# Routing spread over the shared stage's steps, shared weights formed in 11 pieces, attention sums in 12 rounds a head

## The diff under test

Routing is no phase of its own any more: its stages stand between steps 14 and 29 of the shared stage on VectorE, its tiles lie in the area in which the weights were loaded. The shared weights come in 11 pieces, one for each hidden tile (gate, up and down columns together); the first two are loaded before the projection's last iteration, each of the others in the first block, where ScalarE makes the high part after a step's silu, and GpSimd the low part (VectorE for the first piece). The shared stage begins with the block that was projected last, whose tokens stay in SBUF, and its loops are unrolled. GpSimd's scatter of tokens to slots begins when routing has ended. In attention GpSimd adds some sums of pairs once more, two to one, so that a block needs 4 or 8 tiles for its sums; `at_both` has 16 buffers instead of 8.

```diff
+                for f in range(RAW_SLOTS):
+                    load_shared(sp, t, kept, f)
...
+def sum_tiles(j):
+    n = 2 * j + 2
+    tiles = -(-n // (2 * TB)) * TB
+    fours = n - tiles if n > tiles else 0
+    return [(2 * i, 2 * i + 1) for i in range(fours)] + [(p,) for p in range(2 * fours, n)]
...
+        if p0 == 0:
+            unsummed.extend(enumerate(sum_tiles(u % NB)))
+        for waiting in range(first, first + n):
+            values_of[waiting] = n_v
+        sums = []
+        while unsummed and max(p for _, tile in unsummed[:TB] for p in tile) < p0 + n:
+            sums += unsummed[:TB]
+            del unsummed[:TB]
+        for _, tile in sums:
+            for p in tile:
+                sums_of[first - p0 + p] = n_v
+        plan.append(("burst", u, n_v, first, p0, n, tuple(sums)))
...
-                            wait_taken(act, pair)
+                        if b % 2 == 0 and pair >= P_SLOTS:
+                            act.wait_ge(v_done, values_of[pair - P_SLOTS] + 1)
+                            if pair - P_SLOTS in added:
+                                act.wait_ge(both_done, added[pair - P_SLOTS][0])
...
-                        s = pair % P_SLOTS
+                        pair, p = b // 2, kt // 2
+                        s, d = pair % P_SLOTS, pair % Q_SLOTS
                         if u % NB == 0:
                             continue
                         pool.wait_ge(b_free, b + 1)
-                        wait_taken(pool, pair)
-                        pool.tensor_tensor(both[:, s, c0:], ex[:, s, 0, c0:], ex[:, s, 1, c0:],
+                        if pair >= Q_SLOTS and pair - Q_SLOTS in added:
+                            pool.wait_ge(v_done, sums_of[pair - Q_SLOTS] + 1)
+                        pool.tensor_tensor(both[:, d, c0:], ex[:, s, 0, c0:], ex[:, s, 1, c0:],
                                            ALU.add).then_inc(both_done, 1)
+                        if added[pair][1] > added[pair][0]:
+                            pool.wait_ge(both_done, added[pair][0])
+                            one = (pair - 1) % Q_SLOTS
+                            pool.tensor_tensor(both[:, one, c0:], both[:, one, c0:], both[:, d, c0:],
+                                               ALU.add).then_inc(both_done, 1)
...
-                        for p in range(p0 + n - sums, p0 + n):
-                            s, y = (pair + p - p0) % P_SLOTS, p % TB
+                        for i, tile in sums:
+                            one, y = pair - p0 + tile[0], i % TB
                             if j > 0:
-                                c0 = first_column(j, 2 * p)
-                                mm = pe.matmul(ps_s[y * HD:(y + 1) * HD, c0:], ones[:, :], both[:, s, c0:],
-                                               start=p < TB, stop=p >= 2 * j + 2 - TB)
+                                c0 = first_column(j, 2 * tile[0])
+                                mm = pe.matmul(ps_s[y * HD:(y + 1) * HD, c0:], ones[:, :], both[:, one % Q_SLOTS, c0:],
+                                               start=i < TB, stop=i >= len(sum_tiles(j)) - TB)
...
-def routing_phase(nc, t, kept):
...
+def shared_phase(nc, t, kept):
 
 
     ctx, sb, ps, sem = open_scope(nc)
+    FC = FS // P
+    N = NB * FC
+    ORDER = (NB - 1, *range(NB - 1))
     WHOLE = [P, NT, E]
+    RAW = 2 * D + D
+    CUTS = RAW // D
...
+                load_tokens(1)
+                sp.dma_start(base[:, :], base_rows[ORDER[0]]).then_inc(base_loaded, 16)
+                for f in range(RAW_SLOTS, FC):
+                    if f == RAW_SLOTS:
+                        sp.wait_ge(first_lo, 1)
+                    else:
+                        sp.wait_ge(raw_lo, CUTS * (f - RAW_SLOTS))
+                    load_shared(sp, t, kept, f)
+                    if f == RAW_SLOTS:
+                        sp.dma_start(experts[:, :], t["experts"].partition_broadcast(P)).then_inc(consts, 16)
+                        sp.dma_start(upper_f[:, :], t["upper"]).then_inc(consts, 16)
+                        sp.wait_ge(zeros_done, 1)
+                        sp.dma_start(t["slot_token"].rearrange("(p n) a -> p (n a)", p=P), empty[:, :]).then_inc(table_clear, 16)
...
+                for i in range(NB):
+                    if i + 2 < NB:
+                        sp.wait_ge(h_done, (i + 1) * FC)
+                        load_tokens(i + 2)
+                    sp.wait_ge(y_taken, (i + 1) * TB)
+                    sp.dma_start(base_rows[ORDER[i]], base[:, :]).then_inc(stored, 16)
+                    sp.wait_ge(stored, 16 * (i + 1))
+                    if i + 1 < NB:
+                        sp.dma_start(base[:, :], base_rows[ORDER[i + 1]]).then_inc(base_loaded, 16)
...
+                for f in range(1, FC):
+                    pool.wait_ge(raw_hi, f + 1)
+                    for c in range(CUTS):
+                        cols = slice(c * D, (c + 1) * D)
+                        pool.tensor_tensor(w[:, 1, f, cols], raw[:, f % RAW_SLOTS, cols], as_f32(w[:, 0, f, cols]),
+                                           ALU.subtract).then_inc(raw_lo, 1)
+                pool.wait_ge(token_set, 1)
+                pool.wait_ge(table_clear, 16)
+                pool.wait_ge(routed, 1)
...
+                def high(f):
+                    act.wait_ge(raw_loaded[f % RAW_SLOTS], 48 * (f // RAW_SLOTS + 1))
+                    act.activation(w[:, 0, f], raw[:, f % RAW_SLOTS], ACT.Copy).then_inc(raw_hi, 1)
+                for f in range(RAW_SLOTS):
+                    high(f)
+                act.activation(kept["shared_gate"][:, :], kept["logits"][:, :, E], ACT.Sigmoid).then_inc(gates_ready, 1)
+                for n in range(N):
+                    act.wait_ge(h_done, n + 1)
+                    if n >= 1:
+                        act.wait_ge(hid_done, n)
+                    act.activation(gate[:, :], ps_h[n % 2][:, 0], ACT.Silu).then_inc(gate_done, 1)
+                    if n + RAW_SLOTS < FC:
+                        high(n + RAW_SLOTS)
+                    if n == ROUTE_AT:
+                        act.wait_ge(probs_ready, 1)
+                        act.activation(probs, work, ACT.Exp).then_inc(exp_done, 1)
...
+                def routing(stage):
+                    if stage == 0:
+                        dve.wait_ge(raw_lo, CUTS * (FC - 1))
+                        dve.wait_ge(consts, 32)
+                        link(dve.tensor_copy(upper[:, :], upper_f[:, :]))
+                        link(dve.memset(ones_b[:, :], 1.0))
+                        link(dve.tensor_reduce(one[:, :], logits, AX.X, ALU.max))
+                        dve.tensor_tensor(work, logits, per_tile(one[:, :]), ALU.subtract).then_inc(probs_ready, 1)
...
+                    if 2 <= stage < 6:
+                        for i in range((stage - 2) * NT // 4, (stage - 1) * NT // 4):
+                            link(dve.max(best[:, i], probs[:, i]))
+                            dve.max_index(best_at[:, i], best[:, i], probs[:, i]).then_inc(found, 1)
+                    if stage == 6:
+                        dve.wait_ge(found, NT)
+                        link(dve.tensor_copy(at_f[:, :, :], best_at))
+                        picked(0, mask_b)
+                        counted(1)
...
+                    if 11 <= stage < 11 + TOPK:
+                        k = stage - 11
+                        picked(k, chosen)
+                        link(dve.tensor_tensor(work, place_sb, chosen, ALU.mult))
+                        link(dve.tensor_reduce(place[:, k], work, AX.X, ALU.add))
...
+                dve.wait_ge(raw_hi, 1)
+                dve.tensor_tensor(w[:, 1, 0], raw[:, 0], as_f32(w[:, 0, 0]), ALU.subtract).then_inc(first_lo, 1)
+                hidden(0)
+                for n in range(N):
+                    if n + 1 < N:
+                        hidden(n + 1)
+                    if n % FC == FC - 1:
+                        take(n // FC)
+                    if 0 <= n + 1 - ROUTE_AT <= 11 + TOPK:
+                        routing(n + 1 - ROUTE_AT)
...
+                        pe.wait_ge(f_loaded[i % 2], 16 * ((i + 1) // 2))
+                    if n == 0:
+                        pe.wait_ge(first_lo, 1)
+                    elif n < FC:
+                        pe.wait_ge(raw_lo, CUTS * f)
+                    if n >= 2:
+                        pe.wait_ge(hid_done, n - 1)
+                    if n == PLACE_AT + 2:
+                        pe.wait_ge(place_taken, 1)
...
+def load_shared(sp, t, kept, f):
+    raw, done = kept["shared_raw"][:, f % RAW_SLOTS], kept[f"raw_loaded{f % RAW_SLOTS}"]
+    for g, name in enumerate(("sw_gate", "sw_up")):
+        sp.dma_start(raw[:, g * D:(g + 1) * D].rearrange("p (c n) -> p c n", n=P),
+                     t[name].rearrange("(c p) n -> p c n", p=P)[:, :, f * P:(f + 1) * P]).then_inc(done, 16)
+    sp.dma_start(raw[:, 2 * D:], t["sw_down"][f * P:(f + 1) * P, :]).then_inc(done, 16)
...
-            routing_phase(nc, t, kept)
```

(206 more changed lines are left out.)

210 lines of the change are left out of this document (72 added, 138 removed).

## What the kernel has to compute

```python
xn = layernorm(x)
# attention: 16 heads of 32, causal, ALiBi bias
scores = q @ k.T / sqrt(32) + slopes * (k_pos - q_pos)     # -inf above the diagonal
att = softmax(scores) @ v @ wo + bo
# feed-forward: rms norm, router, shared expert
f = w_norm * xn * rsqrt(mean(xn * xn) + 1e-6)
w_topk, sel = top_k(softmax(f @ w_router), 4)              # 32 experts, at most 256 tokens each
sh = sigmoid(f @ w_shared_gate) * ((silu(f @ sw_gate) * (f @ sw_up)) @ sw_down)   # 1408 wide
routed = sum of w_topk * expert(f) over the chosen experts, in the order of the tokens' places
out = x + att + xn + routed + sh
```

## The kernel as it stood

| what | us |
|---|---|
| median of 3 runs | 4136.28 |
| the profiled execution, its span | 4138.65, 4136.9 |
| TensorE busy in the span | 3854.3 (93%) |
| VectorE, ScalarE, GpSimd busy | 2452.7, 1766.3, 1994.5 |
| TensorE busy from 400 to 500 us | 8.07 of 100 |
| TensorE busy from 500 to 900 us (shared stage) | 399.96 of 400 |
| TensorE busy from 2000 to 3400 us (attention) | 1383.37 of 1400 |
| GpSimd busy from 2000 to 3400 us | 839.76 of 1400 |
| attention, by the windows | about 1300 to 3540 |

### Its profile

How to read it: one execution, slowest core, us unless ns; L and a number is a source line. 1 busy time by engine, 2 the same in 40 slices (tenths; PEclk the granted TensorE clock), 3 DMA queues, 4 the chain that set the end, 5 groups by cost and what they waited for, 6 DMA issues and landing times. The chain is left out here.

```text
span 4136.9 us, 65840 instructions
## 1 busy us (share of the span) xinstructions
PE 3854.3 (93%) x23012; PEld 2412.2 (58%) x23012; DVE 2452.7 (59%) x4402; ACT 1766.3 (43%) x3188; POOL 1994.5 (48%) x2047
## 2 busy tenths in 40 slices
PE   5998299999976999999999999999999999889998
PEld 4766188888863444444444444444444444579998
DVE  6775622222235667667676676776676666356665
ACT  1110200000002555555555555555555555346664
POOL 4452555400002665565566555655655565315554
PEclk9999599999997999999999999999999999999999
DMA  4666411111103011111111110111111110378887
GB/s 165 246 223 236 134 42 42 41 42 44 44 31 86 11 37 28 32 31 33 28 31 36 29 32 27 37 28 32 31 33 31 29 36 5 135 232 225 228 231 170
DMA packets 228892, 332.11 MB, mean 80 GB/s; under 512 B 40704, under 2 KB 124032, under 8 KB 226560
## 3 DMA queue, kind: packets, MB, share of 16 engines
q1 hardware_dynamic: 197296, 273.22, 20.3%
q0 software_dynamic: 18432, 33.67, 4.6%
q10 hardware_dynamic: 12896, 21.70, 1.6%
HBM read 210.33 MB, written 118.16 MB: 79 GB/s over the span
## 5 line engine op out<-in xcount | busy, mean ns | idle before, releaser
L769 POOL TENSOR_TENSOR at_both<-at_ex 128x512 f32<-128x512 f32 x1120 | 1363.6, 1233 | 963.7 <-ACT at_ex L735 960.8
L791 DVE TENSOR_REDUCE at_part_max<-at_ps_a 128x1 f32<-128x512 f32 (+3 forms) x2304 | 1358.5, 638 | 566.4 <-PE at_ps_a L900 501.5
L735 ACT ACTIVATE at_ex<-at_ps_b 128x512 f32<-128x512 f32 (+1 forms) x2304 | 1206.7, 586 | 811.2 <-PE at_ps_b L922 535.8
L900 PE MATMUL at_ps_a<-at_k,at_q 98*128 98x512 f32 (+3 forms) x2304 | 948.0, 413 | 62.9 <-DVE at_max_row L808 31.4
L922 PE MATMUL at_ps_b<-at_q,at_k 100*128 100x512 f32 (+1 forms) x2304 | 986.6, 432 | 19.7 <-DMA at_q<-at_max_row 9.0
L922 PEld LDWEIGHTS at_ps_b<-at_q,at_k 100*128 100x128 f32 x2304 | 439.3, 191 | 504.2 <-issue 288.1
L942 PE MATMUL at_ps_o<-at_ex,at_v 128*32 128x512 f32 (+1 forms) x4608 | 612.5, 587 | 0.4 <-POOL at_both L769 0.4
L900 PEld LDWEIGHTS at_ps_a<-at_k,at_q 98*128 98x128 f32 x2304 | 447.9, 194 | 181.7 <-DVE at_part_max L791 40.1
L1295 PE MATMUL sh_ps_h<-sh_fT,kept_shared_in 128*128 128x512 f32 x2112 | 495.9, 391 | 22.5 <-DMA sh_fT<-scratch_fT_part 22.5
L1295 PEld LDWEIGHTS sh_ps_h<-sh_fT,kept_shared_in 128*128 128x128 f32 x2112 | 398.3, 189 | 106.7 <-DMA sh_fT<-scratch_fT_part 23.4
L1247 DVE TENSOR_TENSOR sh_hid<-sh_ps_h,sh_gate 128x512 f32<-128x512 f32 x88 | 60.8, 691 | 540.1 <-ACT sh_gate L1228 540.1
(11 more groups left out here) (161 smaller groups left out, 3675.5 us busy)
## 6 DMA issues: line engine op xcount, KB each, us to landing
at_q<-scratch_q_part SPq DMA_DIRECT2D x384, 64.0 KB
at_k<-scratch_k_part SPq DMA_DIRECT2D x384, 64.0 KB
kept_raw_in<-in_w_gate SPq DMA_DIRECT2D x32, 704.0 KB, 5.0
kept_raw_in<-in_w_up SPq DMA_DIRECT2D x32, 704.0 KB, 6.8
scratch_fT_part<-pr_fT SPq DMA_DIRECT2D x8, 2048.0 KB, 17.6
scratch_q_part<-pr_qk_part SPq DMA_DIRECT2D x16, 1024.0 KB, 5.3
scratch_k_part<-pr_qk_part SPq DMA_DIRECT2D x16, 1024.0 KB, 8.3
sh_fT<-scratch_fT_part SPq DMA_DIRECT2D x8, 2048.0 KB, 8.7
```

What stands on the lines that cost most here:

```text
L735: act.activation(ex[:, pair % P_SLOTS, b % 2, c0:], ps_b[b % 3][:, c0:], ACT.Exp).then_inc(b_free, 1)
L769: pool.tensor_tensor(both[:, s, c0:], ex[:, s, 0, c0:], ex[:, s, 1, c0:], ALU.add).then_inc(both_done, 1)
L791: dve.reduce_max(part_max[:, i % TB, k0 // MAXW:k0 // MAXW + 1], ps_a[a % A_SLOTS][:, 0:width], AX.X).then_inc(a_free, 1)
L900: mm = pe.matmul(bank[:, 0:width], q[g][0:R_MAX, i * P:(i + 1) * P], k[g][0:R_MAX, k0:k0 + width], start=True, stop=not diagonal)
```

## Timing with the edit

New time over old: 0.9568, so faster.

The changed kernel takes 3958.05 us (median of 4 runs, 3957.39 to 3959.55) where the kernel before takes 4136.59 us beside it: a ratio of 0.9568, 95% interval 0.9556 to 0.9579. The forecast was 3954 us.

| stretch | before, us | after, us | difference |
|---|---|---|---|
| start to the end of the last projection matmul | 401.3 | 398.8 | -2.5 |
| from there to the first shared matmul | 93.8 | 9.6 | -84.2 |
| from there to the first attention matmul | 743.5 | 743.2 | -0.3 |
| from there to the last attention matmul | 2325.2 | 2232.1 | -93.1 |
| output and experts | 573.1 | 571.9 | -1.2 |

The account below looks back on a forecast made before the run. TensorE was taken as the limit in attention, and as standing still between projection and shared stage. From 4136 us, 78 us for that gap and 104 us for the sums were subtracted, giving 3954 us, range 3905 to 4010.

Parts of the forecast that it names:

- The gap: Between projection and shared stage, where TensorE stands 93.8 us: 10 us stay for the first block's needs, 84 us go.
- The routing stages: In the shared stage: routing stages of a few us fit into steps of 8.4 us.
- The third piece: Start of the shared stage: this weight piece queues behind 3 MB of token and base loads, taking 6 us back.
- The price of the sums: Attention: 832 fewer sum records at 0.149 us each save 124 us, all on TensorE's path.
- GpSimd's share: Attention blocks with 8 and 16 pairs: GpSimd just keeps up, last sums sometimes wait; 20 us taken back, 104 kept.
- The sum: Whole kernel: 78 us from the gap and 104 us from attention, 4136 - 78 - 104 = 3954 us.
- The rival: Attention: GpSimd's adds lie one behind another on every sum's path, adding 513 us, 4447 us; chance of slower 0.04.

## Looking back

### Why the prediction was right, and which of its terms were mis-sized

3954 us were forecast and 3958.05 measured. The main cause of the gain is TensorE time on the path, won in two places. 84.2 us come from the gap between projection and shared stage, which fell from 93.8 to 9.6 us; 93.1 us come from attention, where TensorE has 12 rounds of sums a head instead of 20. With the sums undone and the rest of the change kept the kernel took 4052.18 us and attention was as long as before (2325.4 us); with the sums alone changed it took 4044.07 us, with the gap as before (94.0 us). The two gains add.

- *The gap.* The forecast left 10 us in it: 6.3 us of the projection's end, one ScalarE copy and one VectorE subtraction. Measured: 9.6 us. The routing stages cost nothing in the steps, as forecast: the shared stage took 743.2 us, before 743.5. What had filled the gap was two chains side by side: GpSimd formed weights until 461.8 us, VectorE routed until 485.9 us, and the tokens' load ended the gap at 495.1 us. With all weights formed before the first step, and routing left in the steps, the gap was 65.4 us; so moving routing away alone would have left most of it, and forming the pieces within the steps gave 55.8 us. How the other 28.4 us divide between the routing chain and the tokens' load was not run for the old order. Reading the first block's tokens back from memory instead of keeping them cost 4.6 us.
- *The third piece* of the weights was to be late, by 6 us, behind 3 MB of loads. This step failed. The piece was late (its load landed at 418.3, some 10 us after its issue), but TensorE did not wait: it had 48 matmuls up and 12 down to do first, the early ones at half clock (granted 0.50 from 405 to 410 us), and the piece was ready 0.4 us before its turn. That was in part luck: the 48 matmuls took 12.95 us (408.41 to 421.36), and at full clock 24 of them take 5.44 us (424.08 to 429.52), so without the slow start TensorE would have stood for some 1.7 us (an estimate). The gain there was 84, not 78 us.
- *The price of the sums* was too high: 832 records at 0.149 us, from the group's busy time over its records, made 124 us. Without the second adds, and with TensorE's rounds as in the change, attention was 106.8 us shorter than before. That is 0.83 us for each of the 128 rounds gone. Two things were off, in opposite directions. The busy time is too high a price: it counts a matmul to its modelled end, which the next one overlaps, and over the 304 rounds of the kernel before it is 334.8 / 304 = 1.10 us a round. And the unit that costs is the round, not the record: 48 of the 128 rounds gone were only half full, so counting records made the saving look smaller. With 1.10 us a round the forecast would have been 141 us; that it came to 124 is luck. Two rounds in the timeline of the kernel before, and, as the last two lines, a step without a round in the changed kernel:

```profile
3528.00 1.04 PE L948 MATMUL at_ps_s<-at_both,at_ones 128*32 128x512 f32 x8
3528.97 0.50 PE L922 MATMUL at_ps_b<-at_q,at_k 100*128 100x512 f32 x1
...
3536.66 1.05 PE L942 MATMUL at_ps_o<-at_ex,at_v 128*32 128x512 f32 x8
3537.55 1.02 PE L948 MATMUL at_ps_s<-at_both,at_ones 128*32 128x512 f32 x4
3538.50 0.96 PE L922 MATMUL at_ps_b<-at_q,at_k 100*128 100x512 f32 x3
...
2149.96 1.06 PE L967 MATMUL at_ps_o<-at_ex,at_v 128*32 128x512 f32 x8
2150.96 0.50 PE L947 MATMUL at_ps_b<-at_q,at_k 100*128 100x512 f32 x1
```

  A round of four tiles (x8, two records a tile) holds the next matmul off for 0.97 us, one of only two tiles (x4) for 0.95. From the start of the values' matmuls (L942) to the next score it is 1.84 us with a round between (3536.66 to 3538.50), and 1.00 us without one (2149.96 to 2150.96), which leaves 0.84 us for the round.
- *GpSimd's share* was forecast at 20 us, in the blocks where it has 1.5 adds a pair, all along attention. The size was near, 13.7 us, the place was wrong, so the near size is partly luck. In the whole stage TensorE waited 9.6 us for a second add, and 8.1 us of that are two waits, of 2.91 and 5.19 us, before the two rounds of the last block of the last head. It is a block of 16 pairs, but in the earlier blocks no wait for a second add was over 0.3 us. In the last one the row maxima are done (the last such matmul starts at 3338.2, attention ends at 3383.7), so TensorE has less to do for a pair and GpSimd sets the pace: busy 36.87 of the 38 us up to 3378. The granted clock fell to 0.50 during the wait of 5.19 us, and TensorE ran at half clock to the end of attention: from the last matmuls of the values to the end took 5.91 us, without the second adds 3.77. Waits and clock together make some 12 of the 13.7 us; the rest is not placed. Elsewhere the adds fill idle time: GpSimd was busy 1870.6 of 2232.2 us.
- *The sum.* 78 + 104 = 182 us were forecast, 178.5 us measured (4136.59 - 3958.05). The total came closer than its terms, by luck: the gap gave 6 us more, the sums 17 us less before GpSimd's share, and that share was 6 us smaller, and these largely cancel.
- *The rival* in which all 513 us of adds lie on the path, 4447 us, was off by far: taking the adds away made the kernel 12.1 us faster.

### What to carry to other kernels

Work that stands alone in a gap is worth moving into the steps of the engine that sets the time, if each part fits the idle time of its engine in one step; when two chains fill the gap side by side, moving one leaves the other's length, so both have to go. Matmuls that share the array in column groups (here four sums at a time) are better priced by rounds, from start to next start, than by records or by busy time; in this kernel a half-filled round cost as much as a full one (0.95 and 0.97 us). A helper engine that keeps up on average can be exposed where the main engine's other work runs out, as in the last block here: look at the end of the stage. Thinning the helper's work there is the remedy that suggests itself; it was not run.

### What the runs showed of the hardware

VectorE's routing ran slower beside GpSimd's subtractions than alone. In the kernel before, with GpSimd forming weights until 461.8 us, adds of 1024 columns took 3.25 us, and right after that an add of 992 columns took 1.19:

```profile
452.98 8.80 POOL L1050 TENSOR_TENSOR kept_shared_out<-ro_raw,kept_shared_out 128x1024 fp32r<-128x1024 f32 x3
454.13 3.25 DVE L1106 TENSOR_TENSOR ro_work<-ro_chosen 128x1024 f32<-128x1024 f32 x1
457.42 3.24 DVE L1107 TENSOR_TENSOR ro_mask<-ro_mask,ro_work 128x1024 f32<-128x1024 f32 x1
...
463.45 1.19 DVE L1116 TENSOR_TENSOR ro_before<-ro_before 128x992 f32<-128x992 f32 x1
```

From 454.0 to 460.6 us ScalarE was idle and no DMA ran, so GpSimd is the only other work in these lines. The comparison against the expert numbers took 3.65 us on average in the old chain and 1.22 us in the changed kernel, where routing begins only when the weights are formed (with bf16 out instead of f32). Over the seven large two-input operations that is some 4 x 2.4 + 3 x 2.0 = 16 us by which the old chain was longer than its work (an estimate, since the forms are not quite the same).

The Trainium skill, page "SBUF — State Buffer", section "Who interferes with whom", says that a VectorE instruction with two SBUF inputs contends with a GpSimd instruction that reads SBUF, and that one with at most one SBUF input, outside the two-port modes, does not. The traces agree on the first: all seven were stretched. For the second speak the 32 MAX8 of the old chain, which read one tensor in SBUF and ran beside GpSimd, and took 176 ns on average, as in the changed kernel, where GpSimd was idle; and attention's reductions, which read PSUM, took 638 ns on average before and after, although GpSimd was busy 1368.1 us of that stage before and 1870.6 us after. But two conversions of the old chain that read one tensor were stretched too, one of 256 columns to 3.15 us (0.29 in the changed kernel), one of 1024 columns to 1.64 us (0.69 once GpSimd was done), here in two views:

```profile
L1100 DVE CAST ro_at_f<-ro_best_at 128x256 f32<-128x256 uint32 x1 | 3.2, 3152 | 0.0
...
460.69 1.64 DVE L1108 CAST ro_mask_b<-ro_mask 128x1024 bf16<-128x1024 f32 x1
...
469.99 0.69 DVE L1118 CAST ro_before_b<-ro_before 128x1024 bf16<-128x1024 f32 x1
```

Whether they ran in a two-port mode no run here shows. They add some 3.8 us to the 16.
